# First four tiles of the second and fourth layer norm in two pieces of two, rounded values first in their products, and fewer constant products ahead of both

## The diff under test

The layer norms of blocks 1 and 3 work on units `(0,2) (2,4) (4,8) (8,12) (12,16)` in place of four chunks of four tiles. In the products, the first chunk runs in these two halves: for each half first all matmuls with `xh`, after a wait for `xh` alone, then those with `xl`. `idle_product` ahead of `prod1` goes from 4 and 4 to 0 and 2, and ahead of `prod3` from 10 to 4. The signal counts follow, and block 2's layer norm keeps its four chunks. The core of the diff:

```diff
+def ln_units(s):
+
+    return [(0, 2), (2, 4), (4, 8), (8, 12), (12, 16)] if s in SPLIT else [(0, 4), (4, 8), (8, 12), (12, 16)]
...
-            def std(s, c):
-                cs = slice(4 * c, 4 * c + 4)
-                act.wait_ge(*at("ln_mv", s, 4 * c + 4))
+            def std(s, u):
+                a, b = ln_units(s)[u]
+                cs = slice(a, b)
+                act.wait_ge(*at("ln_mv", s, b))
                 nc.scalar.activation(lnp[:, 0, cs], mv[:, cs, 1], ACT.Sqrt,
                                      bias=eps[:, 2:3] if s in SPLIT else eps[:, 0:1],
                                      scale=1.0 / (S * S) if s in SPLIT else 1.0).then_inc(sem("ln_std"), 1)
 
-            def normal(s, c):
-                act.wait_ge(*at("ln_r", s, c + 1))
-                for t in range(4 * c + (2 if s else 0), 4 * c + 4):
+            def normal(s, u):
+                a, b = ln_units(s)[u]
+                act.wait_ge(*at("ln_r", s, u + 1))
+                for t in range((a + b) // 2 if s else a, b):
                     nc.scalar.activation(h_nat[:, t, :], x_nat[:, t, :], ACT.Relu,
                                          bias=lnp[:, 2, t:t + 1], scale=lnp[:, 1, t:t + 1])\
                         .then_inc(sem("ln_h_act"), 1)
                 if s in SPLIT:
-                    normed(act, s, c)
-                    nc.scalar.activation(xh[:, 4 * c:4 * c + 4, :], h_nat[:, 4 * c:4 * c + 4, :],
+                    normed(act, s, b)
+                    nc.scalar.activation(xh[:, a:b, :], h_nat[:, a:b, :],
                                          ACT.Relu).then_inc(sem("x_hi"), 1)
 
             def layernorm(s, behind=lambda c: None):
 
-                for c in range(4):
-                    std(s, c)
-                    normal(s, c)
-                    behind(c)
+                for u in range(len(ln_units(s))):
+                    std(s, u)
+                    normal(s, u)
+                    behind(u)
...
-            def moments(s, c):
-
-                for t in range(4 * c, 4 * c + 4):
+            def moments(s, u):
+
+                a, b = ln_units(s)[u]
+                for t in range(a, b):
                     own.did(V.bn_stats(stats[:, t, :], x_nat[:, t, :]))
                 own.settle()
-                for t in range(4 * c, 4 * c + 4):
+                for t in range(a, b):
                     V.bn_aggr(mv[:, t, :], stats[:, t, :]).then_inc(sem("ln_mv"), 1)
 
-            def normal(s, c):
-                cs = slice(4 * c, 4 * c + 4)
-                dve.wait_ge(*at("ln_std", s, c + 1))
+            def normal(s, u):
+                a, b = ln_units(s)[u]
+                cs = slice(a, b)
+                dve.wait_ge(*at("ln_std", s, u + 1))
                 own.did(V.reciprocal(lnp[:, 1, cs], lnp[:, 0, cs]))
                 own.settle()
                 if s == 2:
@@ -1075,28 +1086,28 @@
                 V.scalar_tensor_tensor(lnp[:, 2, cs], mv[:, cs, 0], -1.0, lnp[:, 1, cs], ALU.mult, ALU.mult)\
                     .then_inc(sem("ln_r"), 1)
                 if s:
-                    dve.wait_ge(*at("ln_r", s, c + 1))
-                    for t in (4 * c, 4 * c + 1):
+                    dve.wait_ge(*at("ln_r", s, u + 1))
+                    for t in range(a, (a + b) // 2):
                         V.tensor_scalar(h_nat[:, t, :], x_nat[:, t, :], lnp[:, 1, t:t + 1],
                                         lnp[:, 2, t:t + 1], ALU.mult, ALU.add).then_inc(sem("ln_h"), 1)
 
-            def layernorm(s, ready, behind=lambda c: None):
-
-                def low(c):
-                    cs = slice(4 * c, 4 * c + 4)
-                    dve.wait_ge(*at("x_hi", s, c + 1))
+            def layernorm(s, ready, behind=lambda u: None):
+
+                def low(u):
+                    cs = slice(*ln_units(s)[u])
+                    dve.wait_ge(*at("x_hi", s, u + 1))
                     V.scalar_tensor_tensor(xl[:, cs, :].rearrange("p a b -> p (a b)"),
                                            h_nat[:, cs, :].rearrange("p a b -> p (a b)"), 0.0,
                                            xh[:, cs, :].rearrange("p a b -> p (a b)"), ALU.max, ALU.subtract)\
                         .then_inc(sem("x_lo"), 1)
 
-                for c in range(4):
-                    ready(c)
-                    moments(s, c)
-                    normal(s, c)
+                for u, (a, b) in enumerate(ln_units(s)):
+                    ready(a, b)
+                    moments(s, u)
+                    normal(s, u)
                     if s in SPLIT:
-                        low(c)
-                    behind(c)
+                        low(u)
+                    behind(u)
...
-            def add_message(q):
-
-                if q < 2:
+            def add_message(a, b):
+
+                q = a // 4
+                if a in (0, 4):
                     inverse_sums(q, slice(0, 4) if q == 0 else slice(4, 16))
                 bk.wait_full(dve, "msg_nat", q)
-                for t in range(4 * q, 4 * q + 4):
+                for t in range(a, b):
                     ins = V.scalar_tensor_tensor(x_nat[:, t, :], aux("msg_nat", q)[:, blk(t)], csum[:, 0, t:t + 1],
                                                  x_nat[:, t, :], ALU.mult, ALU.add)
-                bk.read(ins, "msg_nat", q)
-                bk.wait_read(dve, "msg_nat", q)
+                if b % 4:
+                    own.did(ins)
+                    own.settle()
+                else:
+                    bk.read(ins, "msg_nat", q)
+                    bk.wait_read(dve, "msg_nat", q)
 
             layernorm(1, add_message)
...
-            def add_unet(q):
+            def add_unet(a, b):
+                q = a // 4
                 bk.wait_full(dve, "unet_nat", q)
-                xc = x_nat[:, 4 * q:4 * q + 4, :].rearrange("p a b -> p (a b)")
-                bk.read(V.tensor_tensor(xc, aux("unet_nat", q), xc, ALU.add), "unet_nat", q)
-                bk.wait_read(dve, "unet_nat", q)
+                xc = x_nat[:, a:b, :].rearrange("p a b -> p (a b)")
+                ins = V.tensor_tensor(xc, aux("unet_nat", q)[:, (a % 4) * P:(a % 4 + b - a) * P], xc, ALU.add)
+                if b % 4:
+                    own.did(ins)
+                    own.settle()
+                else:
+                    bk.read(ins, "unet_nat", q)
+                    bk.wait_read(dve, "unet_nat", q)
 
             layernorm(3, add_unet)
...
-            def product(stage, ready, correction, passes, ahead=lambda c, part: None, hooks={}):
+            def product(stage, ready, correction, passes, ahead=lambda c, part: None, hooks={}, halves=None):
...
+                def first_chunk(stage, pairs):
+                    for u, (a, b) in enumerate(ln_units(stage)[0:2]):
+                        pe.wait_ge(*at("x_hi", stage, u + 1))
+                        for k in range(a, b):
+                            step(k, [pair for pair in pairs if pair[1] is xh], start=(k == 0))
+                        pe.wait_ge(*at("x_lo", stage, u + 1))
+                        for k in range(a, b):
+                            step(k, [pair for pair in pairs if pair[1] is xl])
+
                 for s, (wait, pairs) in enumerate(passes):
                     wait()
                     last = s == len(passes) - 1
                     for c in range(3 if last else 4):
+                        if s == 0 and c == 0 and halves:
+                            first_chunk(halves, pairs)
+                            continue
                         if s == 0:
                             ready(c)
                         a = 4 * c
...
             def x_ready(s):
                 def wait(c):
-                    pe.wait_ge(*at("x_hi", s, c + 1))
-                    pe.wait_ge(*at("x_lo", s, c + 1))
+                    pe.wait_ge(*at("x_hi", s, c + 2))
+                    pe.wait_ge(*at("x_lo", s, c + 2))
                 return wait
 
             column_sums(0, range(0, 4))
             to_natural("msg_nat", lambda q: bk.wait_read(pe, "msg", q), zT0, 0, [0])
-            idle_product("prod1", 0, 4)
             column_sums(1, range(4, 16))
             to_natural("msg_nat", lambda q: bk.wait_read(pe, "msg", q), zT0, 0, [1, 2, 3])
             for q in range(4):
                 bk.wait_read(pe, "adjT", 60 + q)
             pe.wait_ge(sem("at_hi"), 64)
-            idle_product("prod1", 0, 4)
+            idle_product("prod1", 0, 2)
 
             product("prod1", x_ready(1), None, [(lambda: None, both)], hooks={
                 (0, 1): [lambda: repeat_dn(0, "dnrow0", [0]), lambda: h_transposed_chunk(1, 0),
                          lambda: h_transposed_chunk(1, 1), lambda: repeat_dn(0, "dnrow0", [1])],
                 (0, 2): [lambda: repeat_dn(0, "dnrow0", [2]), lambda: h_transposed_chunk(1, 2),
-                         lambda: h_transposed_chunk(1, 3), lambda: repeat_dn(0, "dnrow0", [3])]})
```

(22 more changed lines are left out.)

## The program it belongs to

```python
h = jnp.maximum(_layernorm(x, axis=-1), 0.0)
x = x + _L0_gnn_ref(h, adj)          # (adj.T @ h) / column sums of adj
h = jnp.maximum(_layernorm(x, axis=-1), 0.0)
x = x + _L1_gnn_ref(h, adj, W, b)    # relu([h, adj @ h] @ W.T + b)
h = jnp.maximum(_layernorm(x, axis=-1), 0.0)
x = x + _L2_gnn_ref(h, adj, ...)     # graph U-Net: 7 convolutions, 3 poolings
h = jnp.maximum(_layernorm(x, axis=-1), 0.0)
x = x + _L3_gnn_ref(h, adj, weight)  # [h, adj @ h] @ weight
```

## The kernel as it stood

| what | value |
|---|---|
| median of 3 runs | 720.52 us (719.33 to 721.72) |
| the profiled execution's own time, and its span | 722.92 us, 721.2 us |
| TensorE matmuls busy | 690.2 us, 96% of the span |
| VectorE, ScalarE busy | 257.1 us, 215.5 us |
| the chain that ended last, by engine | TensorE 80%, DMA 8%, VectorE 5%, ScalarE 4% |
| matmuls of both products (L1570) | 576, 379 ns each on average, busy 127.1 us |

### One profiled run, no edit

The page is one execution under the profiler, slowest core; times in us unless marked ns, Lnnn a source line. Parts: engine busy times, 40 slices in busy tenths (PEclk is TensorE's granted clock), DMA queues, the critical chain, the costliest instruction groups (busy, mean ns, idle before and its releaser), DMA issues.

```text
span 721.2 us, 9868 instructions
## 1 busy us (share of the span) xinstructions
PE 690.2 (96%) x3571; PEld 373.4 (52%) x3571; DVE 257.1 (36%) x689; ACT 215.5 (30%) x424; POOL 168.8 (23%) x156
## 2 busy tenths in 40 slices
PE   8999999999998989999999999988998999999998
PEld 4555564465544656544444446545454544444445
DVE  5766776033258654200000000242213135344501
ACT  4876633122116644101000002335023332122301
POOL 3999910000004326321011000013200370000000
PEclk9999999999999999999999999999999999999999
DMA  9655279999500592477455013587645596097601
GB/s 326 205 206 214 78 302 403 344 350 339 129 0 3 211 372 87 101 211 186 115 145 145 30 30 111 200 302 244 223 159 176 159 384 238 10 395 272 264 1 59
DMA packets 83910, 139.38 MB, mean 193 GB/s; under 512 B 37928, under 2 KB 63424, under 8 KB 80288
## 3 DMA queue, kind: packets, MB, share of 16 engines
q1 hardware_dynamic: 75936, 107.53, 44.6%
q0 software_dynamic: 7936, 31.34, 12.2%
HBM read 101.34 MB, written 48.00 MB: 207 GB/s over the span
## 4 chain that ended last, share of the span: by engine, by line
PE 80%; DMA 8%; DVE 5%; ACT 4%; issue 2%; POOL 1%; SPq 0%; DVEq 0%; ACTq 0%; POOLq 0%
PE ps L1872 23%; PE ps L1570 17%; PE ps L1527 7%; PE ps L1956 4%; PE ps L1460 4%; DMA big<-adjT_part 4%; PE ps L1755 4%; PE ps L1523 4%; PE ps L1686 3%; PE ps L1467 2%; PE ps L1485 2%; PE ps L1704 2%; PE ps L1556 1%; ACT mid L925 1%; DMA a_rows<-big 1%
## 5 line engine op out<-in xcount | busy, mean ns | idle before, releaser
L1872 PE MATMUL ps<-big 128*128 (+1 forms) x768 | 168.4, 382 | 2.5 <-DVE big L1364 2.5
L1570 PE MATMUL ps<-big,mid 128*128 128x512 f16 (+1 forms) x576 | 127.1, 379 | 1.6 <-DVE mid L1088 1.2
L1872 PEld LDWEIGHTS ps<-big 128*128 (+1 forms) x768 | 75.5, 98 | 93.2 <-issue 4.9
L783 ACT ACTIVATE mid<-ps 128x512 f32<-128x512 f32 (+2 forms) x49 | 27.7, 590 | 234.8 <-PE ps L1872 140.6
L1570 PEld LDWEIGHTS ps<-big,mid 128*128 128x128 f16 (+1 forms) x576 | 56.1, 98 | 68.2 <-issue 4.0
L1105 DVE SCALAR_TENSOR_TENSOR big<-ps,big 128x512 f16<-128x512 f32 x64 | 41.9, 686 | 22.5 <-ACT big L819 22.3
L1527 PE MATMUL ps<-mid 128*128 128x512 f32 x96 | 49.1, 594 | 0.0
L1485 PE MATMUL ps<-big 128*128 128x512 f16 x192 | 48.5, 397 | 0.3 <-DMA big<-adjT_part 0.3
L1467 PE MATMUL ps<-ident,ones 128*128 128x512 f16 x175 | 44.4, 394 | 3.5 <-POOL plus_s L636 2.5
L666 POOL TENSOR_TENSOR mid<-mid 128x2048 f32<-128x2048 f32 x10 | 45.3, 4532 | 0.0
L1388 DVE TENSOR_TENSOR mid<-mid 128x1024 f32<-128x1024 f32 (+1 forms) x6 | 6.8, 1136 | 105.1 <-POOL mid L686 105.1
(11 more groups left out here) (217 smaller groups left out, 811.4 us busy)
## 6 DMA issues: line engine op xcount, KB each, us to landing
big<-adjT_part SPq DMA_DIRECT2D x16, 2048.0 KB, 13.1
adjT_part<-big SPq DMA_DIRECT2D x8, 2048.0 KB, 22.2
mid<-in_adj SPq DMA_DIRECT2D x12, 1024.0 KB, 4.8
res<-in_adj SPq DMA_DIRECT2D x4, 1024.0 KB, 4.9
a1T_rows<-mid SPq DMA_DIRECT2D x8, 512.0 KB, 2.7
a_rows<-big SPq DMA_DIRECT2D x8, 512.0 KB, 3.4
x_nat<-in_x SPq DMA_DIRECT2D x4, 256.0 KB, 6.5
features<-mid SPq DMA_DIRECT2D x1, 1024.0 KB, 25.6
```

The source lines that it names most:

```text
L783: bk.read(nc.scalar.activation(dst, src, ACT.Copy, **kw), stage, i)
L1570: ins = T.matmul(ps[:, q, :], xx[:, k, :], atp[j][:, k, q * 512:(q + 1) * 512], start=start and n == 0, stop=stop and n == len(pairs) - 1, ...
L1872: ins = T.matmul(ps[:, bk.bank(f"sel0_{c}_{half}"), :], sel_b[c % 3][jb][:, k, :], sel_l[jl][:, k, half * 512:(half + 1) * 512], start=sta ...
```

## Timing with the edit

| | before | after |
|---|---|---|
| median (18 runs each) | 720.74 us (718.79 to 724.65) | 724.02 us (721.84 to 727.55) |
| the profiled execution's own time, its span | 722.92 us, 721.2 us | 726.91 us, 725.2 us |
| mean granted clock in it | 0.988 | 0.983 |

What follows compares the result with a forecast made beforehand. TensorE was taken to set the pace, VectorE following closely. Terms of +1.3 and -0.5 us gave 721.3 us; with even odds of a 1.6 us clock drop, the forecast lay between, at 721.8 us, range 719.9 to 723.9.

Steps and rivals of the forecast that it cites:

- Splitting the first four tiles into two units: Layer norms on VectorE: two units of two tiles cost 0.3 + 0.2 + 0.2 + 0.6 = 1.3 us more.
- its gain of 0.5 us in the fourth block: Fourth block's product: TensorE resumes with the second chunk near 673.6 us, where it was 674.1 before.
- Its sum: Whole kernel: +1.3 us at the diagonal blocks and -0.5 us in the fourth block, giving +0.8 us, 721.3 us.
- the steps that are doubled whole: First four tiles on VectorE: square root, reciprocal and shift paid twice, 0.3 + 0.2 + 0.2 us.
- the two rounding steps: First four tiles on VectorE: their fixed part is paid twice, 0.6 us more.
- The early start in the second block: Second block's product: starts some 1.4 us earlier without six constant products, then loses this waiting for the diagonal blocks.
- the forecast 2.6: Diagonal blocks: TensorE arrives near 121.0 us, idles about 2.6 us and goes on at 123.7.
- the wait for the second chunk: Fourth block: TensorE wants the second chunk's parts at 671.8 us, but VectorE has them at 673.4.
- a drop of 1.6 us: After the new idle time ahead of the diagonal blocks: 4 us at clock 0.59, costing 1.6 us, even odds.
- its strongest slower case: Clock drops after both waits, ahead of diagonal blocks and fourth block's second chunk, 1.6 us each: 724.5 us.

## Review

### Why the prediction was wrong

The forecast was 721.8 us, a difference within 0.3% as the likeliest case, and a range up to 723.9. Measured were 724.02 us, 0.47% slower.

The main cause is the one that the forecast named. Splitting the first four tiles into two units makes VectorE slower, and VectorE has no slack where TensorE, after two chunks of the second block's product, takes the scaled identity blocks (the diagonal blocks) from it. This costs 1.63 us. Two steps of the forecast failed. It put the split at 1.3 us, where it measured 1.63 in the second block and 1.70 to 1.97 in the fourth. And by that, and by a slower restart of TensorE behind it (0.48 us after the last value for 0.15), its gain of 0.5 us in the fourth block became a loss, of 0.1 to 0.4 us at full clock and of 2.1 us in the profiled execution, whose clock fell. Its sum was +0.8 us; the medians differ by 3.3.

1. **The split costs VectorE time, and the diagonal blocks pass it on to the end: rightly named, sized too small.** The cost was 1.63 us: from the first column sum to the matmul that repeats the diagonal blocks it took 29.53 us before, and 31.16 to 31.18 in the three traces that split one chunk there and leave the row sum on VectorE; the two traces without that split show 29.54 and 29.55. With all four chunks split it took 36.07, four times 1.63 more, and the kernel was 10.5 us slower (7.1 to 13.8). With the change in the second block alone it was 2.9 us slower (1.3 to 4.5). The forecast counted the steps that are doubled whole (square root, reciprocal, shift: 0.7 us, measured 0.63) and the two rounding steps. The rounding steps were put at 0.6 us and cost 2 x 0.42 - 0.63 and 2 x 0.42 - 0.69, together 0.36. It left out that groups of small instructions don't halve either: statistics took 0.49 us for two tiles against 0.87 for four, aggregates 0.25 against 0.38, message additions 0.61 against 1.13, normalisation on ScalarE 0.49 for one against 0.88 for two. That is 0.11, 0.12, 0.09 and 0.10, 0.4 us for both halves together. The other 0.2 us of the 1.63 are, as an estimate, the gaps of 0.03 to 0.1 us between steps, of which there are now twice as many.

   For the steps of which one instruction became two, the Trainium skill names such a cost in "VectorE: DVE Perf Modes", section "The TRN2 errata": many small tiles pay a fixed latency each, and a large one pays it once. The trace agrees: the rest `xl` took 0.69 us for 512 columns and 0.42 for 256, so 0.15 us of it doesn't shrink.

2. **The early start in the second block: forecast as 1.4 us gained, then lost at the blocks.** Most of it never came. The product started 8.10 us after the first column sum, against 8.62 before, and then its first 96 matmuls took 21.93 us against 20.88, so TensorE reached the blocks 0.5 us later than before, not 1.4 us earlier. Two things were missed. The last message transposes need the bank that the second half of the first chunk still has to read. It was read 6.22 us after the first column sum, against 3.20 before, and in the kernel with the change in the second block alone the transposes waited 1.24 us for it. And the granted clock, at 0.57 for 4.0 us before, was at 0.50 for 4.0 us and at 0.66 for 3.0 more. None of this cost time by itself, because VectorE came later still: the wait at the blocks was 1.14 us, not the forecast 2.6. But it bounds what a faster VectorE could give back. With only the constants taken out, the product did start 0.85 us earlier (7.77 us after the first column sum), its clock stayed at 1.00, and TensorE waited 0.90 us at the blocks.

3. **The fourth block: forecast as 0.5 us gained, measured as 0.1 to 0.4 us lost, without the clock.** The early start was nearly as forecast: 3.97 us after the transposes of the U-Net's output, forecast 3.6, before 5.89. It was forecast that most of it would be lost again in the wait for the second chunk, and all of it was: that chunk started 13.21 us after the transposes (12.92 with the fourth block's change alone), forecast 12.3, before 12.80. The mis-sized term is again the two halves: they took VectorE 6.99 us against 5.02 (6.72 in the kernel with the fourth block's change alone), where the forecast added 1.3. Then TensorE began 0.48 us after the last value was written, against 0.15 at the product's start before.

4. **The clock: a drop of 1.6 us was given even odds, at the diagonal blocks.** Nothing fell there, where the idle time was 1.14 us. It fell behind the fourth block's wait of 2.16 us: 32 matmuls took 8.77 us for 7.07, 1.7 us. A drop at that place was in the forecast only as part of its strongest slower case, 724.5 us, with drops at both places; the stated range ended below it. The length of the wait alone didn't decide it. Behind the same wait in two other traces (1.91 and 2.09 us) the clock did not fall, and in the kernel with constants in that wait it did not fall behind an idle 2.16 us ahead of the product either; with only the constants taken out it fell after an idle 2.48 us. "TensorE: Matmul & The Clock Gate", section "What's actually happening", of the Trainium skill says of a kernel's first matmuls that the point at which the clock rises varies from run to run of one kernel. No run here shows that; the traces here show equal waits of 2.16 us with and without a drop. So the profiled execution's 2.1 us in the fourth block need not be the typical cost: the fourth block's change alone measured +1.2 us, with an interval from -0.6 to +2.9.

5. **What is shown and what stays open.** Of the 3.3 us between the medians, 1.63 are shown as VectorE's delay at the diagonal blocks. The fourth block's later second chunk adds 0.1 to 0.4, and the lower clock 1.7 in the executions that have it there; how many do wasn't measured. An estimate from the mean granted clock of each timed execution fills the rest: it averaged 0.9869 over 18 executions of the changed kernel and 0.9929 over 35 of the kernel before, of another set. Of these 0.0060, the 3.4 us more at half clock around the second block's start make 0.0024, which hide behind VectorE. Among the 35 executions 0.001 less clock goes with 0.39 us more time, so the other 0.0036 would be 1.4 us, and 1.63, 0.1 to 0.4 and 1.4 make 3.1 to 3.4. But this is a correlation, and it doesn't say where the clock fell. Filling the fourth block's wait with eight constants gave a clock of 1.00 in its trace, and yet 3.8 us slower than before (2.2 to 5.4); there the adjacency's copy came late and the constants held the second chunk themselves, so the clock's share of the median is argued, not shown. With the last row sum moved to ScalarE the diagonal blocks came 2.4 us earlier and the wait at them disappeared, but TensorE itself was late, since its 96 matmuls took 22.92 us at a lower clock: the repeat started only 0.3 us earlier than in the changed kernel. That kernel measured +0.3 us (-1.9 to +2.5), and its trace has no drop of the clock in the fourth block; whether that makes up the whole difference is open. The split with all the constants kept, and the order with the rounded parts first by itself, were not tried.

### What to carry to other kernels

Before splitting a step to start its consumer earlier, follow the producer's engine to the end of its chain: here the split paid at the product's start and was charged at the next place where TensorE needed VectorE. Look in the trace for places where two engines arrive within 0.1 us of each other; there a delay of either one holds the other. Price a split by measured groups of half the count, since halves of short instructions cost more than half, and check which buffers the second half keeps from being freed.

### What the runs showed of the hardware that was not expected

- The length of an idle time of about 2 us ahead of dense matmuls didn't decide what the clock did: after 1.91, 1.95, 2.09 and in one trace 2.16 us it stayed at 1.00, after 2.16 us in another and 2.48 us it was 0.61 and 0.64 over the next 4.4 us. After 5.94 us it was 0.50.
- TensorE needed 0.47 to 0.48 us from VectorE's last write to the first matmul of the second chunk, which is the body of a loop, in all three traces in which it waited there for VectorE (the write's end at 675.94 and the matmul at 676.42 in the changed kernel). At the start of the product, which is straight code, it was 0.15 us before the change. That the loop is the reason wasn't tried.
- A TensorE clock of 0.50 can last while dense matmuls run without a gap: with the row sum moved it stood there from 98 to 104 us, with 96 dense matmuls running since 100.54.
